# Layer 0 cross attention ordered in cycles of two key tiles, with shared maxima banks and a joined negated maximum

## The diff under test

Slots go in cycles of two: on TensorE one maxima product, the scores of two slots, another maxima product, the values of the two slots of the cycle before, and then the rest, sorted by the part of the array that they use. The output projection is cut into two halves of 64 output columns. Scores have four banks (before three), maxima and all the rest share three banks in turn (before two and two). The maxima over the 77 context keys are kept beside those over the two halves of the 1024 rows, so that one reduction over the three writes them where the transpose reads them; the sign is turned by ScalarE as it copies the transpose.

```diff
-        mxa, mc, mx = sb("mxa", [P, 2, 2, HN, TC]), sb("mc", [P, 2, HN, TC]), sb("mx", [P, HN, TC])
+        mxa = sb("mxa", [P, 2, 3, HN, TC])
...
+        CYCLES, VALUE_STEPS, LEAD = Q * NT9 // 2, 5, 11
+        ORDER = (8, 0, 1, 2, 3, 4, 5, 6, 7)
+        PIECES = [(q, i) for q in range(Q) for i in ORDER]
+        def slots_of(m):
+            return (2 * m, 2 * m + 1) if m < CYCLES else ()
+        def valued_in(m):
+            return (2 * m - 2, 2 * m - 1) if m else ()
+        def maxima_in(m):
+            return PIECES[2 * m + LEAD:2 * m + LEAD + 2]
+        def narrow_in(m):
...
+            u, i = divmod(m, NT9)
             out = []
+            if u and i == 2:
+                out += [("sums", 2 * u - 1, 0), ("y", 2 * u - 2, 0), ("y", 2 * u - 2, 1)]
+            if u and i == 5:
+                out += [("y", 2 * u - 1, 0), ("y", 2 * u - 1, 1)]
+            if i == 6:
+                out.append(("sums", 2 * u, 0))
             return out
+        def full_in(m):
...
+            step = {(0, 3): 0, (0, 4): 1, (0, 7): 2, (1, 3): 3, (1, 7): 4}.get((u % 2, i))
+            ahead_v = [("v", u // 2 + 1, step)] if step is not None and u // 2 + 1 < GROUPS else []
+            more = u + 1 < U
+            return {0: [("q", u + 1, 0), ("k", u + 1, 0)] if more else [],
+                    1: [("k", u + 1, 2), ("k", u + 1, 1)] if more else [],
+                    3: [("turn", 2 * u + 1, 0)] + ahead_v,
+                    4: ahead_v,
+                    6: [("q", u + 1, 1)] if more else [],
+                    7: ahead_v + ([("turn", 2 * u + 2, 0)] if more else [])}.get(i, [])
+        def late_in(m):
+            return [o for o in others_in(m)[-1:] if o[0] in "kq"] if m >= 0 else []
...
+        turning = itertools.cycle((5, 6, 7))
+        pair_of = lambda piece: [(f"m{piece[0]}_{piece[1]}_{a}", next(turning)) for a in range(HN)]
+        fills = [(f"s{n}_{a}", 2 * (n % 2) + a) for n in range(Q * NT9) for a in range(HN)] + [(f"o{q}", 4) for q in range(Q)]
...
# TensorE: the output projection, and the order
-                            ins = pe.matmul(out[:, a * D:(a + 1) * D], oT[:, x % 2, j * P:(j + 1) * P], wo[:, x // 2 % PAIRS, :], start=True, stop=True)
+                            for c in range(2):
+                                at = j * P + c * HD
+                                ins = pe.matmul(out[SIDE[c], a * D:(a + 1) * D], oT[:, x % 2, at:at + HD], wo[:, x // 2 % PAIRS, :],
+                                                start=True, stop=True, skip_group_check=True)
...
-                scores(0)
-                for n in range(Q * NT9):
-                    q, t = divmod(n, NT9)
-                    if n + 1 < Q * NT9:
-                        scores(n + 1)
-                    for m in maxima_in(q, t):
-                        maxima(*m)
-                    values(n)
-                    for o in others_in(q, t):
+                for m in range(CYCLES + 1):
+                    pieces = maxima_in(m)
+                    for p in pieces[:1]:
+                        maxima(*p)
+                    for n in slots_of(m):
+                        scores(n)
+                    for p in pieces[1:]:
+                        maxima(*p)
+                    straddles = m % NT9 == 5
+                    for n in valued_in(m):
+                        values(n)
+                        if straddles and n % 2 == 0:
+                            for o in narrow_in(m):
+                                other(*o)
+                    if not straddles:
+                        for o in narrow_in(m):
+                            other(*o)
+                    for o in full_in(m):
                         other(*o)
...
# ScalarE
-                        act.activation(mrows[:, x % 2, :], src, ACT.Copy).then_inc(bk.release(name), 1)
+                        act.activation(mrows[:, x % 2, :], src, ACT.Copy, scale=-1.0).then_inc(bk.release(name), 1)
...
+                for m in range(CYCLES):
+                    u, i = divmod(m, NT9)
+                    probabilities(2 * m)
+                    if i == 5:
+                        heads_out(2 * u)
+                    probabilities(2 * m + 1)
+                    if u and i == 0:
+                        heads_out(2 * u - 1)
+                    for o in others_in(m):
+                        other(*o)
...
# VectorE
-                    link(dve.tensor_tensor(mx[:], mxa[:, q % 2, 0], mxa[:, q % 2, 1], ALU.max))
-                    link(dve.tensor_tensor(mx[:], mx[:], mc[:, q % 2], ALU.max))
...
-                    dve.tensor_scalar(nm[:].rearrange("p j (a s) -> p a j s", s=HD)[:, :, :, 0], mx[:], -1.0, None, ALU.mult).then_inc(nm_made.sem, 1)
+                    dve.tensor_reduce(nm[:].rearrange("p j (a s) -> p a j s", s=HD)[:, :, :, 0], mxa[:, q % 2].rearrange("p h a j -> p a j h"),
+                                      AXX, ALU.max).then_inc(nm_made.sem, 1)
...
+                for m in range(CYCLES):
+                    u, i = divmod(m, NT9)
+                    pieces = maxima_in(m)
+                    for p in pieces[:1]:
+                        maxima(*p)
+                    for o in late_in(m - 1):
+                        other(*o)
+                    if i == 3:
+                        negated(2 * u + 1)
+                    for p in pieces[1:]:
+                        maxima(*p)
+                    if u + 1 < U and i == 7:
+                        negated(2 * u + 2)
+                    if u and i == 3:
+                        invert(2 * u - 1, 0)
+                        invert(2 * u - 1, 1)
...
+                    if i == 8:
+                        invert(2 * u, 2)
+                        invert(2 * u, 3)
+                        scale(2 * u)
+                    late = late_in(m)
+                    for o in others_in(m):
+                        if o not in late:
                             other(*o)
```

More of the change, by code:

```diff
@@ L757, in stage_l0_xattn @@
         Q, GROUPS = 2 * U, U // 2
[L758 to L761, removed]
+        CYCLES, VALUE_STEPS, LEAD = Q * NT9 // 2, 5, 11
         KCOLS = [(0, CH), (CH, CH), (S, LP)]
-        MAXIMA_AT = {0: (1, 2), 1: (1, 3), 2: (1, 4), 3: (1, 5), 4: (1, 6), 5: (1, 7), 6: (2, 8), 7: (2, 0), 8: (2, 1)}
@@ L765, in stage_l0_xattn @@
[L765 to L773, removed]
-            out = []
[L775 to L786, removed]
-            return out
+        ORDER = (8, 0, 1, 2, 3, 4, 5, 6, 7)
@@ new lines, in stage_l0_xattn @@
+        PIECES = [(q, i) for q in range(Q) for i in ORDER]
[6 more added lines that the diff above has]
+        def narrow_in(m):
+            if m == CYCLES:
+                return []
+            u, i = divmod(m, NT9)
+            out = []
+            if u and i == 2:
[4 more added lines that the diff above has]
+                out.append(("sums", 2 * u, 0))
+            return out
@@ L790, in stage_l0_xattn, with others_in @@
+        def others_in(m):
+            return narrow_in(m) + full_in(m)
+        def late_in(m):
+            return [o for o in others_in(m)[-1:] if o[0] in "kq"] if m >= 0 else []
         opened = [("k", 0, i) for i in range(3)] + [("q", 0, 0)]
         between = [("q", 0, 1)] + [("v", 0, i) for i in range(VALUE_STEPS)]
[L792 to L800, removed]
+        early, ahead = [(0, i) for i in range(9)], PIECES[9:LEAD]
@@ new lines, in stage_l0_xattn @@
+        tail = [("y", Q - 2, 0), ("y", Q - 2, 1), ("sums", Q - 1, 0), ("y", Q - 1, 0), ("y", Q - 1, 1)]
+        everything = opened + between + [("turn", 0, 0)] + [o for m in range(CYCLES) for o in others_in(m)] + tail
+        misc = {o: f"{o[0]}{o[1]}_{o[2]}" for o in everything}
+        assert sorted(early + ahead + [p for m in range(CYCLES) for p in maxima_in(m)]) == sorted(PIECES)
+        turning = itertools.cycle((5, 6, 7))
+        pair_of = lambda piece: [(f"m{piece[0]}_{piece[1]}_{a}", next(turning)) for a in range(HN)]
@@ new lines, in stage_l0_xattn @@
+        fills = [(f"s{n}_{a}", 2 * (n % 2) + a) for n in range(Q * NT9) for a in range(HN)] + [(f"o{q}", 4) for q in range(Q)]
+        first = [(f"m{q}_{i}_{a}", 2 * (n % 2) + a) for n, (q, i) in enumerate(early + ahead[:1]) for a in range(HN)]
+        fills = first + fills
+        fills += [(misc[o], next(turning)) for o in opened + between]
+        for piece in ahead[1:]:
+            fills += pair_of(piece)
+        fills.append((misc["turn", 0, 0], next(turning)))
+        for m in range(CYCLES):
+            for piece in maxima_in(m)[:1]:
+                fills += pair_of(piece)
+            for piece in maxima_in(m)[1:]:
+                fills += pair_of(piece)
+            fills += [(misc[o], next(turning)) for o in others_in(m)]
@@ L801, in stage_l0_xattn @@
+        fills += [(misc[o], next(turning)) for o in tail]
         bk = Banks(g, fills)
-        assert len(items) == 9 * Q
-        split_no = {o: i for i, o in enumerate(o for o in others if o[0] in "kq")}
```

(71 more changed lines are left out.)

## What the kernel has to compute

```python
def _L0_xattn_ref(x, latents, mask, g1, b1, g2, b2, Wq, Wkv, Wout):
    xn = layer_norm(x, g1, b1)
    ln_lat = layer_norm(latents, g2, b2)
    q = ln_lat @ Wq
    kv = jnp.concatenate([xn, ln_lat], axis=1) @ Wkv
    k, v = jnp.split(kv, 2, axis=-1)
    q, k, v = (to_heads(q), to_heads(k), to_heads(v))
    weight = jnp.einsum('bhld,bhnd->bhln', q * scale, k * scale)
    weight = jnp.where(full_mask[:, None, None, :], weight, neg)
    weight = jax.nn.softmax(weight.astype(jnp.float32), axis=-1)
    out = jnp.einsum('bhln,bhnd->bhld', weight, v)
    return out.transpose(0, 2, 1, 3).reshape(b, l, heads * dim_head) @ Wout

x = x + _L0_xattn_ref(ctx_1024, _layernorm(x, axis=-1), mask_BxS2_bk0, L0_xattn_g1, L0_xattn_b1, ...)
```

## The kernel as it stood

| What | Number |
|---|---|
| Median time of 3 runs | 3188.6 us |
| The profiled execution's own time | 3187.78 us |
| Its span in the trace | 3186.1 us |
| Score products (L863) run from, to | 209.4 to 1165.9 us |
| Busy in 620 to 720 us: PE, DVE, ACT, POOL | 100.00, 69.28, 44.84, 67.13 us |
| Granted TensorE clock in 620 to 720 us | 1.00 |
| One reduction of maxima (L1023, 512 of them) | mean 685 ns |
| One reciprocal of a quarter of the sums (L1067, 128) | mean 919 ns |
| A value product (L873) ahead of the denominators (L900): starts at 705.85 and 706.76 us | 0.91 us apart |

### Profiler output for the unedited kernel

One profiled execution on the slowest core, in us unless ns is written; L12 is line 12 of the kernel. 1 busy time (PEld: TensorE's weight loads), 2 busy tenths in 40 slices (PEclk: granted clock), 3 DMA queues, 4 the chain that ended last, 5 costly groups with the idle time before them and its releaser, 6 DMA issues. The chain is left out here.

```text
span 3186.1 us, 49434 instructions
## 1 busy us (share of the span) xinstructions
PE 2869.2 (90%) x18742; PEld 1952.6 (61%) x18742; DVE 1948.6 (61%) x3120; ACT 1457.5 (46%) x2409; POOL 1213.5 (38%) x1003
## 2 busy tenths in 40 slices
PE   7879999999999989999998697799788789899877
PEld 6745555555555538878885465799666456444455
DVE  6656676766666754224226775555546768777676
ACT  4324444444444444333323264577432644455664
POOL 0136666666666650000004441466233422222232
PEclk9979999999999989999999897899899899799989
DMA  3000000000000002111100004677400000000010
GB/s 99 17 1 1 1 1 1 1 1 1 1 1 1 1 16 60 47 40 50 51 21 32 22 1 133 207 197 199 138 1 2 19 11 1 2 1 1 1 34 27
DMA packets 108692, 115.06 MB, mean 36 GB/s; under 512 B 13875, under 2 KB 93773, under 8 KB 108461
## 3 DMA queue, kind: packets, MB, share of 16 engines
q1 hardware_dynamic: 94733, 98.18, 9.8%
q0 software_dynamic: 7488, 9.48, 1.6%
q10 hardware_dynamic: 6240, 4.26, 0.4%
HBM read 101.34 MB, written 11.47 MB: 35 GB/s over the span
## 5 line engine op out<-in xcount | busy, mean ns | idle before, releaser
L839 POOL TENSOR_TENSOR ws<-ws 128x512 f32<-128x512 f32 (+1 forms) x448 | 570.7, 1297 | 206.7 <-ACT ws L965 206.6
L1023 DVE TENSOR_REDUCE mxa<-ps 128x1 f32<-128x512 f32 x512 | 329.5, 685 | 289.3 <-PE ps L885 289.1
L965 ACT ACTIVATE ws<-ps 128x512 f32<-128x512 f32 x512 | 277.8, 594 | 278.6 <-PE ps L860 254.0
L873 PE MATMUL ps<-ws,v 128*64 128x512 f32 (+1 forms) x1152 | 311.6, 619 | 0.0
L1222 POOL TENSOR_TENSOR x<-x,ys 128x256 f32<-128x256 f32 x16 | 11.8, 738 | 506.5 <-DVE ys L1433 506.5
L3791 ACT ACTIVATE pT<-ps 128x1024 f32<-128x1024 f32 (+1 forms) x192 | 150.0, 812 | 104.6 <-PE ps L3706 104.4
L3804 DVE TENSOR_REDUCE mx<-ps 128x2 f32<-128x1024 f32 (+1 forms) x192 | 175.4, 953 | 35.3 <-PE ps L3692 29.9
L1877 POOL TENSOR_TENSOR e<-e,sm 128x1232 f32<-128x1232 f32 x48 | 107.9, 2247 | 173.3 <-DVE sm L2147 173.3
L2607 DVE TENSOR_TENSOR w_lo<-w2a,w_hi 128x2048 fp32r<-128x2048 f32 x39 | 89.4, 2293 | 101.1 <-ACT w_hi L2494 101.1
L2406 PE MATMUL ps<-xT,w1r 128*128 128x128 f32 x1248 | 148.0, 278 | 0.0
L2406 PEld LDWEIGHTS ps<-xT,w1r 128*128 128x128 f32 x1248 | 144.8, 195 | 0.0
(11 more groups left out here) (545 smaller groups left out, 7371.1 us busy)
## 6 DMA issues: line engine op xcount, KB each, us to landing
w1r<-in_f_w SPq DMA_DIRECT2D x39, 1024.0 KB, 5.3
w_raw<-in_c_h SPq DMA_DIRECT2D x32, 512.0 KB, 3.7
w2a<-in_f_w SPq DMA_DIRECT2D x8, 1024.0 KB, 13.1
w_raw<-in_c_w SPq DMA_DIRECT2D x32, 128.0 KB, 2.3
x<-in_x SPq DMA_DIRECT2D x1, 2048.0 KB, 8.4
moe_rows<-rowbuf ACTq DMA_DIRECT2D x4, 512.0 KB, 8.4
moe_acc<-x ACTq DMA_DIRECT2D x1, 2048.0 KB, 8.0
x<-moe_acc SPq DMA_DIRECT2D x4, 512.0 KB, 5.5
```

What stands on the lines that cost most here:

```text
L839: pool.tensor_tensor(now[0:r, :], now[0:r, :], pf[0:r, n % RING, a, :], ALU.add).then_inc(added.sem, 1)
L873: ins = pe.matmul(g.bk(3)[SIDE[a], :], v[0:r, u // 2 % 2, t, u % 2 * P + a * HD:u % 2 * P + (a + 1) * HD], pf[0:r, n % RING, a, :], start= ...
L965: act.activation(pf[0:r, n % RING, a, :], g.bk(bk.bank[f"s{n}_{a}"])[0:r, :], ACT.Exp, bias=bias)\
L1023: dve.tensor_reduce(mxa[:, q % 2, half, a, j:j + 1], g.bk(4 + a), AXX, ALU.max).then_inc(bk.release(f"m{q}_{i}_{a}"), 1)
```

## Measured

The edit saved 1.5% of the run time.

The changed kernel takes 3142.1 us (median of 4 runs, 3138.7 to 3143.9) against 3187.5 us before: 45.4 us less, ratio 0.9854, 95% interval 0.9841 to 0.9867. The first weight product of the next stage starts at 1148.61 us instead of 1193.43 us, so nearly all of it is won in the stage that was changed.

The account below looks back on a forecast made before the run. The prediction took TensorE as the bound in layer 0 cross attention: 3188.6 us, less 70 us of borders, plus 16 us of waits for shared banks, is about 3135 us, range 3114 to 3162 us.

Parts of the forecast that it names:

- 70 us saved at borders: On TensorE's path: 144 x 0.21 = 30 us, 128 x 0.20 = 26 us and 144 x 0.10 = 14 us removed.
- The main cause: In layer 0 cross attention TensorE is busy all 100 us at full clock, and every border between blocks costs it time.
- 30 + 14 = 44 us: Removed on TensorE: 144 row blocks at 0.21 us, 30 us, and 144 column blocks at 0.10 us, 14 us.
- the forecast's prices: Border cost on TensorE: 0.21 us a row block, 0.20 us a full block, 0.10 us a column block.
- The count of full blocks in all: Blocks over TensorE's full array: about 216 before and 88 after, so 128 x 0.20 = 26 us removed.
- the term given back: TensorE waits for the three banks shared by maxima and the rest: 1 us a pair of quarters, 16 us in all.
- the forecast's 5.2 us: VectorE's four reductions, two reciprocals and a scaling in cycles without a full block, against some 4.4 us of TensorE.
- The strongest way to slower: VectorE's burst and shared banks hold TensorE up 0.6 us in all 144 cycles: 86 us back, about 3205 us; slower 0.07.

## Review

### Why the prediction was near, and which steps of it missed

The kernel became 45.4 us faster because TensorE, which bounds this stage, crosses fewer borders between blocks that use different parts of its array; waits for banks took about half of that saving back. The forecast was 3135 us: 70 us saved at borders, 16 us given back in waits for shared banks. Measured were 3142.1 us, inside the range of 3114 to 3162 us.

- **The main cause held: TensorE was the bound, and changing the part of the array in use costs it time.** The trace before shows it: 0.21 us more for a block over 64 rows, 0.20 us for a full one. With VectorE reducing only half of the columns, so that it holds up neither kernel much, alternating between scores and values instead of grouping them took 3153.5 us against 3114.1 us. That is 39.4 us for about 142 row blocks (over 64 rows of the array) and 142 column blocks (into 64 of its columns). The traces of the two have 44.2 us between them in this stage, 0.31 us a pair, as the forecast had (30 + 14 = 44 us); 4.4 us came back in later stages, where the granted clock was at its lower level (1.2 GHz) for 269 us instead of 280 us, for a reason not shown. Between the two kinds of block the forecast's prices were off: value products of two slots take 2 x 1.01 us apart and 1.87 us together, so 0.15 us a column block and not 0.10 us, which leaves about 0.16 us for a row block by this difference. The Trainium skill, page "TensorEngine Tiling (Array Packing)", section Tiling Modes, says that a change of the tiling mode drains TensorE; the trace fits that, with 0.10 us more on each side of a row block or a full block.

- **The forecast added nothing for cutting the output projection into halves, and that held.** Alone in the kernel before, the cut took 3175.3 us against 3188.4 us: 13.1 us for 62 full blocks, 0.21 us each. The count of full blocks in all was too high: by the lists of the order there are 203 before and 83 after, not 216 and 88, so 24 us are to be expected of them instead of 26 us. The joining of the others was not run alone; in the traces two query or key projections take 2.96 us in one block and 2 x 1.58 us in two, 0.20 us less.

- **The step that missed is the term given back: about 35 us, not 16, and most of it in another place.** With VectorE reducing half of the columns and TensorE's work unchanged the kernel took 3114.1 us instead of 3142.1 us, 28.0 us less, and some waits were left even there. The trace of the changed kernel gives the whole: TensorE works in cycles of two slots (a slot is one key tile of a quarter), and a cycle's block of two maxima products and the scores of two slots takes 2.50 us at the shortest; the 105 such blocks from 219 us on take about 35 us more than that together. The forecast put the loss in the cycles where VectorE has reciprocals and a scaling but TensorE no full block. Behind those 24 cycles lie about 13 us, near the 16 us forecast (a scaling takes 0.87 us at the median, where the forecast's 5.2 us leave 0.6 us for it). It overlooked that VectorE takes the low part (what the rounded high part leaves) of the last key or query projection of a cycle only behind the first maxima reductions of the next, while the bank is already due for the second maxima product: 0.47 us of wait at 719 us, and about 21 us in the 43 cycles after such a projection. Taking that pass at once gave 3123.1 us, 19.1 us less, and left about 5 us in these 43 cycles and the 13 us in the others: this part of the loss was the order of VectorE's work, not its amount. The cycles that the forecast named look like this in the changed kernel, first VectorE, then TensorE:

```profile
730.02 0.88 DVE L1125 TENSOR_TENSOR oT<-oraw,rec 128x512 f32<-128x512 f32 x1
730.83 1.87 DVE L1074 TENSOR_REDUCE mxa<-ps 128x1 f32<-128x512 f32 x3
```

```profile
730.95 0.41 PE L894 MATMUL ps<-mrows,ones_r 64*128 64x512 f32 x2
731.18 0.88 PE L920 MATMUL ps<-kH,qH 64*128 64x512 f32 x2
731.98 1.94 PE L907 MATMUL ps<-ws,v 128*64 128x512 f32 x8
```

  The first reduction waits behind the scaling of the heads; the second product of the pair at 731.18 us waits for its bank, and the pair costs 0.80 us instead of 0.33 us. These 13 us are read from the trace; no run took the bursts away alone.

- **Two small gains were not forecast, and they make part of the nearness luck.** The joined maxima and the sign on ScalarE were put at nothing, as VectorE isn't the bound; alone in the kernel before they gave 6.3 us (3.2 to 9.2), of which the trace places about 1 us. And the first scores start at 202.7 us instead of 209.4 us, as VectorE now makes the first negated maxima ahead of the next quarter's reductions: TensorE transposes them at 199.60 us instead of 207.59 us. Added up: 44 us and 24 us of borders, 6.7 us and 6.3 us of these gains, less 35 us of waits and 3 us at the stage's end (26.5 us instead of 23.9 us from the last value products to the next stage's first weight product), some 43 us of the 45.4 us. The terms come from different runs and traces, so 2 us between the sums say nothing. The loss was 19 us larger than forecast, and 13 us of gains that nobody forecast hid most of that.

- **The strongest way to slower, 0.6 us of wait in every cycle, did not come.** The waits sum to about 35 us, 0.24 us a cycle on average.

### What to carry to other kernels

Where TensorE is busy throughout, read the distance between the starts of neighbouring groups: what the first and last pair of a block cost above the inner ones is the price of the border, and the number of borders times that price is what grouping can bring. Grouping products also brings the demands on shared banks closer together; so look at the order of whoever empties the banks, since one pass put behind two reductions cost 19 us here, beside the 45 us that were won. A full-width product whose neighbours use column halves already can be worth splitting into halves too; here that gave 13.1 us.

### What the runs showed of the hardware

The split of the output projection's 128 products by output columns doubled their number and made the stage 13.1 us shorter: two halves at once cost no more than the whole, and the border is saved. TensorE was busy for all 100 us from 620 to 720 us before, and for 99.00 us after, with the scores of 32 slots instead of 30: at the same granted clock of 1.00 the borders had counted as busy. The waits were as little to be seen in the busy share: of some 35 us of them after 219 us, only 6.3 us stand in the trace as idle time ahead of the maxima products (L920).
